# Turning attention probabilities in 32-row quarters instead of 64-row halves, with a new order of work

## Chip, cores and metric

The kernel runs on one core of a Trainium2 chip. The metric is the device time of one execution in microseconds (us), lower is better. A profiled execution gives a trace of every instruction on the engines PE (matrix products and their weight loads, PEld), DVE (vector), ACT (activations), POOL (general) and SP, which starts the transfers.

## The reference

Two layers on 32 independent graphs of 256 nodes with 256 features, in float32, all with one adjacency matrix:

```
h = relu(layernorm(x))
q, k, v = h @ Wq.T + bq, h @ Wk.T + bk, h @ Wv.T + bv        # 8 heads of 32
p = softmax(where(adj == 0, -inf, q @ k.T / sqrt(32)))        # per head, 256 x 256
x = x + concat(p @ v) @ Wo.T + bo
h = relu(layernorm(x))
x = x + deg * (h @ Wi.T + b) + adj @ (h @ Wj.T)
```

## The kernel before

A graph's 256 nodes are two tiles (t) of 128 partitions. Its 256 features, and so its 8 heads, are two chunks (c) of four heads. Float32 accuracy comes from splitting operands into a high part, written by ACT (names ending in _hi), and a low part, written by DVE (_lo; the low part of the attended values by POOL), and from three products for each pair.

Every engine has its own program: a function for each task, and a function step that lists the tasks of one step in a fixed order. pipeline calls step once for each graph; at(-3) means that the task works on the graph three behind the newest. So a graph passes through several steps, and an engine in one step works on up to five graphs. Steps 8 on run in a loop over pairs of steps, the first and last ones are written out. An engine executes its list strictly in order; tasks meet through semaphores (names ending in _ok for results read by others, _mm for PE's products).

One graph's way: statistics_1 (DVE), rsqrt_1 and norm_1 (POOL), turn_input (PE), input_hi and input_lo, project_q, project_k, project_v (PE), q_hi, k_hi, q_lo, k_lo, copy_v. Then scores for chunk 0 and 1 (PE: 24 products each, four heads side by side on 32 rows of the array). For each head row_minima (DVE, two instructions) adds the mask and finds the minimum, and exps (ACT, two activations and two accumulator reads) writes the probabilities PR and their sums. turn_probs (PE) transposes PR into PSUM, copy_probs (ACT) copies that to PT, weigh (PE) multiplies PT with V. The sums are inverted, spread and turned (denominators, turn_denominators, copy_denominators), normalise (DVE) multiplies; attended_hi (ACT), attended_lo (POOL) and project_out (PE) follow; add_input (DVE) adds the residual. The second layer is statistics_2, rsqrt_2, norm_2, turn_hidden, hidden_hi, hidden_lo, neighbours, own and aggregate (PE), with neighbours_hi, neighbours_lo, add_own and add_aggregate, and the store.

PSUM has eight banks, each of 2 x 256 columns, all shared by several results. bank_read, in front of a PE task, waits until the earlier reader of its bank is done; a tuple (pt_ok, -2, 2, 4) means: event 2 of 4 of the graph two before this one.

In turn_probs (line 647 of the profile) the 128 rows of a tile are taken in two halves of 64 rows, which use two halves of the array at once and write to two banks. A call (u) handles two heads with 16 transposes for each half; there are four calls a graph, each into its own pair of banks, and four copies. The copy puts 64-column pieces into order, so that weigh reads 256 columns in a row:

```
act.activation(PT[:, 2 * u:2 * u + 2].rearrange("p h k (t g i) -> p g (h k t) i", t=TT, g=2),
               T_ps[u].rearrange("p g h (m i) -> p g (h m) i", i=P // 2), ACT.Copy)
```

Other lines of the profile: 563 and 570 are the products by feature (Q, K) and by token (V, out, own, neighbours), 577 turn_input and turn_hidden, 625 scores, 660 weigh, 669 turn_denominators, 705 aggregate, 382 row_minima, 388 input_lo and hidden_lo, 290 exps, 299 copy_probs, 212 and 238 the powers on POOL.

## Time and profile before

| | |
|---|---|
| runs, median (lowest to highest) | 604.23 us (603.69 to 604.68) |
| profiled execution, own time / span | 603.57 / 601.3 us |
| granted PE clock, mean over the span | 0.985 |
| PE busy | 576.9 us (96%), 7600 products |
| weight loads busy | 504.6 us (84%) |
| DVE busy | 497.9 us (83%) |
| ACT busy | 510.1 us (85%) |
| POOL busy | 328.4 us (55%) |

The span goes from the first to the last instruction. Busy is the time in which at least one instruction of the engine runs; one that is busy all the time is the bound only if the others wait for it.

### The profile page before, as it was taken

The page shows a single profiled execution, that of the slowest core. Times are in us where ns is not written, and L with a number is a line of the kernel's source. Part 1 is how long each engine was busy: PE and PEld are TensorE (multiplying, and loading weights), DVE is VectorE, ACT ScalarE, POOL GpSimd, SP SyncE. Part 2 cuts the span into 40 slices and gives each one's busy share as a digit, 9 for nine tenths or more (in the row PEclk, how much of TensorE's full clock was granted, in tenths as well). Part 3 has the DMA queues.
Part 4 walks back from the last instruction along what each step waited for, and adds up shares of the span by engine and source line. Part 5 has one row for each costly group of instructions (what it writes and reads, how often), then busy time and mean ns, then how long its engine had stood idle before and what let it go on. Part 6 is the DMA issues. An engine that isn't in the chain of part 4 may idle for free.

```text
span 601.3 us, 22103 instructions
## 1 busy us (share of the span) xinstructions
PE 576.9 (96%) x7600; PEld 504.6 (84%) x7600; DVE 497.9 (83%) x1871; ACT 510.1 (85%) x1447; POOL 328.4 (55%) x293
## 2 busy tenths in 40 slices
PE   7679999999999999999999999999999999999965
PEld 7658899888889988888988888898888889988854
DVE  5878888988888898888889888888988888888841
ACT  2699888998888899888889988889998888899840
POOL 5236655556656555665645566665556666553451
PEclk9899999999999999999999999999999999999996
DMA  7110111111111101111110111111011111100110
GB/s 235 42 37 20 39 54 55 34 40 56 52 38 49 52 27 42 52 52 37 50 52 25 45 52 52 36 52 52 22 47 52 55 38 53 38 19 20 38 37 35
DMA packets 28685, 28.33 MB, mean 47 GB/s; under 512 B 1760, under 2 KB 28512, under 8 KB 28640
## 3 DMA queue, kind: packets, MB, share of 16 engines
q1 hardware_dynamic: 28640, 27.73, 14.9%
q8 instruction: 28, 0.46, 0.3%
q14 instruction: 17, 0.14, 0.1%
HBM read 19.34 MB, written 8.39 MB: 46 GB/s over the span
## 4 chain that ended last, share of the span: by engine, by line
PE 92%; DVE 3%; issue 1%; DMA 1%; ACT 1%; SPq 0%; POOL 0%; POOLq 0%; DVEq 0%
PE banks L570 31%; PE banks L563 16%; PE banks L647 12%; PE banks L660 11%; PE banks L625 10%; PE banks L577 5%; PE banks L705 5%; PE banks L669 3%; DMA adj_both<-in_adjacency 1%; ACT PR L290 1%; DVE K L393 0%; DVE SM L382 0%; DVE bn L399 0%; DVE X L495 0%; POOLq L32 0%
## 5 line engine op out<-in xcount | busy, mean ns | idle before, releaser
L290 ACT ACTIVATE PR<-SM,MN 128x256 f32<-128x256 f32 x512 | 252.9, 504 | 0.0
L382 DVE CUSTOM_DVE_ANT_0 SM<-banks,mask 128x256 f32<-128x256 f32 x512 | 185.7, 419 | 18.5 <-PE banks L625 18.4
L299 ACT ACTIVATE PT<-banks 128x1024 f32<-128x1024 f32 x128 | 124.2, 1026 | 14.9 <-PE banks L647 12.5
L256 POOL TENSOR_TENSOR X1B<-X,deg_bias 128x512 f32<-128x512 f32 x32 | 41.2, 1288 | 127.6 <-DVE X L495 127.6
L290 ACT ACTIVATION_READ_ACCUMULATOR PR<-SM,MN 128x1 f32 x512 | 100.6, 196 | 0.0
L233 POOL TENSOR_TENSOR OT<-OF,OT 128x512 fp32r<-128x512 f32 x32 | 41.3, 1290 | 98.9 <-ACT OT L336 98.9
L246 POOL TENSOR_SCALAR XN<-X,mv,rs 128x256 f32<-128x256 f32 x64 | 82.1, 1287 | 8.1 <-POOL rs L238 8.1
L647 PE MATMUL banks<-idn,PR 64*128 64x64 f32 x2048 | 79.4, 226 | 0.1
L220 POOL TENSOR_SCALAR XN<-X,mv,rs 128x256 f32<-128x256 f32 x64 | 78.7, 1237 | 0.7 <-POOL rs L212 0.7
L647 PEld LDWEIGHTS banks<-idn,PR 64*128 64x128 f32 x2048 | 69.8, 138 | 10.7 <-issue 5.7
L625 PEld LDWEIGHTS banks<-K,Q 32*128 32x128 f32 x1536 | 50.6, 186 | 22.2 <-issue 15.2
L625 PE MATMUL banks<-K,Q 32*128 32x256 f32 x1536 | 63.6, 296 | 4.9 <-issue 3.0
L660 PE MATMUL banks<-PT,V 128*32 128x256 f32 x1024 | 68.3, 385 | 0.0
L563 PEld LDWEIGHTS banks<-HT,w_q 128*128 128x128 f32 x384 | 46.7, 191 | 15.1 <-issue 15.1
L570 PE MATMUL banks<-w_v,HT 128*128 128x256 f32 x384 | 53.5, 287 | 2.4 <-DVE w_v L444 2.4
L563 PE MATMUL banks<-HT,w_q 128*128 128x256 f32 x384 | 53.1, 288 | 2.3 <-DVE HT L388 2.3
L570 PE MATMUL banks<-w_j,GT 128*128 128x256 f32 x384 | 52.2, 286 | 1.6 <-DVE GT L388 1.4
L399 DVE BATCH_NORM_STATS2 bn<-X 128x6 f32<-128x256 f32 x128 | 48.0, 417 | 5.6 <-DMA X<-in_x 4.5
L570 PE MATMUL banks<-w_o,OT 128*128 128x256 f32 x384 | 50.6, 281 | 1.4 <-issue 1.4
L570 PE MATMUL banks<-w_i,GT 128*128 128x256 f32 x384 | 51.9, 285 | 0.0
L330 ACT ACTIVATE RS<-banks 128x512 f32<-128x512 f32 x32 | 19.1, 598 | 38.4 <-PE banks L669 38.4
L570 PEld LDWEIGHTS banks<-w_j,GT 128*128 128x128 f32 x384 | 48.7, 192 | 2.9 <-DVE GT L388 2.2
(64 smaller groups left out, 1012.7 us busy)
## 6 DMA issues: line engine op xcount, KB each, us to landing
X<-in_x SPq DMA_DIRECT2D x32, 256.0 KB, 2.7
XB<-in_x SPq DMA_DIRECT2D x32, 256.0 KB, 2.9
out<-OUT SPq DMA_DIRECT2D x32, 256.0 KB, 2.1
other_raw<-in_other_weights SPq DMA_DIRECT2D x1, 1024.0 KB, 7.5
qk_raw<-in_qk_weights SPq DMA_DIRECT2D x1, 512.0 KB, 3.9
adj_both<-in_adjacency SPq DMA_DIRECT2D x1, 512.0 KB, 6.3
rows<-in_bias_rows SPq DMA_DIRECT2D x1, 384.0 KB, 9.1
idn<-in_ident SPq DMA_DIRECT2D x1, 64.0 KB, 3.8
```

The source lines that it names most:

```text
L220: last = pool.tensor_scalar(XN[p][:, t], X[p][:, t], mv1[p][:, t, 0:1], rs1[p][:, t:t + 1], ALU.subtract, ALU.mult)
L233: pool.tensor_tensor(OT[p][:, 1], OF[p][:], OT[p][:, 0].bitcast(F32), ALU.subtract).then_inc(ot_ok, 1)
L246: last = pool.tensor_scalar(XN2[p][:, t], X1[p][:, t], mv2[p][:, t, 0:1], rs2[p][:, t:t + 1], ALU.subtract, ALU.mult)
L290: last = act.activation(PR[:, h, t], SM[:, h, t], ACT.Exp, scale=-1.0, bias=MN[p][:, h, t:t + 1], accum_out=DEN[p][:, h, t:t + 1])
L299: act.activation(PT[:, 2 * u:2 * u + 2].rearrange("p h k (t g i) -> p g (h k t) i", t=TT, g=2), T_ps[u].rearrange("p g h (m i) -> p g (h m ...
L382: last = dve.tensor_tensor_reduce(out=SM[:, h, t], in0=S_ps[h][:, t], in1=mask[:, t], scale=1.0, scalar=3e38, op0=ALU.add, op1=ALU.min, ac ...
L399: last = dve.bn_stats(bn[p][:, t], src[p][:, t])
L563: last = pe.matmul(dst[:, c], w[:, u, k, P * c:P * c + P], src[:, v, k], start=(n == 0), stop=(n == FC * len(PASSES) - 1))
L570: last = pe.matmul(dst[:, t], src[:, u, k, P * t:P * t + P], w[:, v, k], start=(n == 0), stop=(n == FC * len(PASSES) - 1))
L625: last = pe.matmul(S_ps[HC * c + a][:, t], Q[p][rows_a, u, c, P * t:P * t + P], K[p][rows_a, v, c], start=(i == 0), stop=(i == len(PASSES) ...
L647: last = pe.transpose(T_ps[u][:, g, h % 2, at_col:at_col + P // 2], PR[rows_g, h, t, P * k:P * k + P], idn[rows_g, rows_g])
L660: last = pe.matmul(O_ps[HD * a:HD * a + HD, c], V[p][:, k, HD * h:HD * h + HD], PT[:, h, k], start=(k == 0), stop=(k == TT - 1))
```

## The change

Five edits:

1. turn_probs takes the 128 rows in four quarters of 32 rows, which write to four banks. A call handles a chunk of four heads (64 transposes), so there are two calls a graph; both write to banks 0 to 3.
2. copy_probs copies a chunk with two activations, two banks each, in the layout that PSUM has; weigh reads the pieces in order through its access pattern.
3. scores signals once a chunk instead of once a head.
4. The addition of 1e-5 to the variance goes from DVE (line 409) to POOL, in front of the power, with a wait for its result.
5. The order of tasks on every engine, the banks and the waits on them are laid anew; among them project_q and project_k stand one step later, project_v too.

```diff
-        S_ps = [banks[:, i] for i in (5, 0, 1, 4, 1, 2, 3, 0)]
-        T_ps = [banks[:, 4:6:1], banks[:, 0:2:1], banks[:, 6:8:1], banks[:, 2:4:1]]
+        S_ps = [banks[:, i] for i in (3, 1, 5, 0, 1, 7, 6, 3)]
+        T_ps = [banks[:, b:b + 4] for b in (0, 0)]
         HT_ps, Q_ps, K_ps, V_ps, R_ps, O_ps, Y_ps, GT_ps, MJ_ps, MI_ps, A_ps = (
-            banks[:, i] for i in (7, 7, 3, 2, 6, 6, 5, 5, 1, 4, 2))
+            banks[:, i] for i in (2, 4, 5, 6, 4, 6, 1, 7, 4, 5, 7))
...
     def rsqrt_1(n, half, p):            # rsqrt_2 alike
         pool.wait_ge(st1_ok, n + 1)
+        stand_alone(pool, pool_passed)
+        pool.tensor_scalar(ve1[p][:], mv1[p][:, :, 1], LN_EPS, None, ALU.add).then_inc(ve1_ok, 1)
+        pool.wait_ge(ve1_ok, n + 1)
         pool.tensor_tensor(rs1[p][:], ve1[p][:], minus_half[:], ALU.pow).then_inc(rs1_ok, 1)
...
+    def copy_probs(n, half, p, c):
+        wait(act, o_mm, FC * (n - 1) + c + 1)
+        act.wait_ge(t_mm, FC * n + c + 1)
+        for j in range(2):
+            last = act.activation(PT[:, c, 2 * j:2 * j + 2],
+                                  T_ps[c][:, 2 * j:2 * j + 2].rearrange("p g h n -> p g (h n)"), ACT.Copy)
+        last.then_inc(pt_ok, 1)
...
     def turn_input(n, half, p):
-        bank_read(n, ((pt_ok, -2, 2, 4),), ...)
+        bank_read(n, ((pt_ok, -2, 1, 2),), ...)
...
     def scores(n, half, p, c):          # c == 0; last.then_inc(s_mm, 1) once a chunk
-        bank_read(n, ((pt_ok, -1, 1, 4),), ...)
+        bank_read(n, ((pt_ok, -1, 1, 2), (klo_ok, 0)), ...)
...
+    def turn_probs(n, half, p, c):
+        pe.wait_ge(exp_ok, H * n + HC * (c + 1))
+        if c == 0:
+            bank_read(n, ((min_ok, 0, 7, 8), (x1_ok, -1), (ht_ok, 1)), ...)
+        elif c == 1:
+            bank_read(n, ((pt_ok, 0, 0, 2),), ...)
+        stand_alone(pe, pe_passed)
+        for m, (a, k, t) in enumerate((a, k, t) for a in range(HC) for k in range(TT) for t in range(TT)):
+            for g in range(4):
+                rows_g = slice(HD * g, HD * g + HD)
+                at_col = HD * (m % 8)
+                last = pe.transpose(T_ps[c][:, g, m // 8, at_col:at_col + HD],
+                                    PR[rows_g, HC * c + a, t, P * k:P * k + P], idn[rows_g, rows_g])
+        last.then_inc(t_mm, 1)
...
     def weigh(n, half, p, c):
-                last = pe.matmul(O_ps[HD * a:HD * a + HD, c], V[p][:, k, HD * h:HD * h + HD], PT[:, h, k],
+                last = pe.matmul(O_ps[HD * a:HD * a + HD, c].rearrange("p (t g i) -> p t g i", t=TT, g=4),
+                                 V[p][:, k, HD * h:HD * h + HD],
+                                 PT[:, c].rearrange("p g (h k t i) -> p h k t g i", h=HC, k=TT, t=TT)[:, a, k],
```

The new orders of a step (a number in parentheses is the graph, 0 the newest):

```
PE    project_v(-3) turn_probs 0(-3) project_q(-2) project_k(-2) turn_probs 1(-3) weigh 0(-3)
      turn_hidden(-4) turn_denominators(-3) turn_input(-1) scores 0(-2) weigh 1(-3) neighbours(-4)
      scores 1(-2) own(-4) project_out(-3) aggregate(-4)
ACT   exps 3..7(-3) copy_probs 0(-3) q_hi(-2) k_hi(-2) copy_probs 1(-3) hidden_hi(-4)
      copy_denominators(-3) input_hi(-1) exps 0(-2) attended_hi(-3) neighbours_hi(-4) exps 1, 2(-2)
DVE   denominators(-3) copy_v(-3) q_lo(-2) k_lo(-2) statistics_1(0) hidden_lo(-4) row_minima 0, 1(-2)
      normalise(-3) row_minima 2..5(-2) input_lo(-1) neighbours_lo(-4) row_minima 6, 7(-2)
      add_input(-3) statistics_2(-3) add_own(-4) add_aggregate(-4)
POOL  rsqrt_2(-4) norm_2(-4) rsqrt_1(0) norm_1(0) add_out_bias(-3) attended_lo(-3) add_deg_bias(-4)
SP    load_x(+3) store(-3) load_residual(+2)
```

Of the kernel before, what the change touches and what calls it, by code (L numbers as in the profile page):

```python
# [17 lines left out]
def graph_layers(nc, x, qk_weights, other_weights, biases, bias_rows, adjacency, ident, out):  # L18
# [13 lines left out]
    with ExitStack() as ctx:  # L32
# [31 lines left out]
        def two(name, shape, dt=F32):  # L64
# [19 lines left out]
        PT = sb("PT", [P, H, TT, N])  # L84
# [30 lines left out]
        dve_bn1, dve_mv1, dve_bn2, dve_mv2, dve_rd, dve_passed, pool_passed, rs1_ok, xn1_ok = (  # L115
            sem(n) for n in ("dve_bn1", "dve_mv1", "dve_bn2", "dve_mv2", "dve_rd", "dve_passed", "pool_passed", "rs1_ok", "xn1_ok"))
        xb_ok, ot_ok, rs2_ok, xn2_ok, x1b_ok, pe_passed = (
            sem(n) for n in ("xb_ok", "ot_ok", "rs2_ok", "xn2_ok", "x1b_ok", "pe_passed"))
# [48 lines left out]
        def _(sp):  # L167
# [27 lines left out]
            def step(at):  # L195
                run(store, at(-4))
                run(load_residual, at(-2))
                run(load_x, at(+3))

# [6 lines left out]
        def _(pool):  # L206
# [29 lines left out]
            def rsqrt_2(n, half, p):  # L236
                pool.wait_ge(st2_ok, n + 1)
                pool.tensor_tensor(rs2[p][:], ve2[p][:], minus_half[:], ALU.pow).then_inc(rs2_ok, 1)  # L238
# [19 lines left out]
            def step(at):  # L258
                run(rsqrt_2, at(-4))
                run(norm_2, at(-4))  # L260
                run(rsqrt_1, at(+0))
                run(add_out_bias, at(-3))
                run(norm_1, at(+0))
                run(attended_lo, at(-3))
                run(add_deg_bias, at(-3))
# [5 lines left out]
        def _(act):  # L271
# [11 lines left out]
            def exps(n, half, p, h):  # L283
                act.wait_ge(min_ok, H * n + h + 1)

                wait(act, t_mm, H * (n - 1) + 2 * (h // 2) + 2)
# [7 lines left out]
            def copy_probs(n, half, p, u):  # L294
                if u % 2 == 0:

                    wait(act, o_mm, FC * (n - 1) + u // 2 + 1)
                act.wait_ge(t_mm, H * n + 2 * u + 2)
                act.activation(PT[:, 2 * u:2 * u + 2].rearrange("p h k (t g i) -> p g (h k t) i", t=TT, g=2),  # L299
                               T_ps[u].rearrange("p g h (m i) -> p g (h m) i", i=P // 2), ACT.Copy).then_inc(pt_ok, 1)  # L300
# [7 lines left out]
            def q_hi(n, half, p):  # L308
                act.wait_ge(q_mm, n + 1)

                wait(act, s_mm, H * (n - 1))
# [4 lines left out]
            def k_hi(n, half, p):  # L316
                act.wait_ge(k_mm, n + 1)

                wait(act, s_mm, H * (n - 1))
# [30 lines left out]
            def step(at):  # L350
                run(exps, at(-3), 5)
                run(exps, at(-3), 6)
                run(exps, at(-3), 7)
                run(k_hi, at(-2))
                run(copy_probs, at(-3), 0)
                run(copy_probs, at(-3), 1)
                run(copy_probs, at(-3), 2)
                run(copy_denominators, at(-3))
                run(copy_probs, at(-3), 3)
                run(input_hi, at(-1))  # L360
                run(hidden_hi, at(-4))
# [13 lines left out]
        def _(dve):  # L375
            def row_minima(n, half, p, h):
                dve.wait_ge(s_mm, H * n + HC * (h // HC + 1))
# [9 lines left out]
            def relu_lo(dst, src, ok):  # L387
                dve.scalar_tensor_tensor(out=dst[:, 1], in0=src, scalar=0.0, in1=dst[:, 0].bitcast(F32),  # L388
# [8 lines left out]
            def statistics(n, p, src, bn, mv, ve, bn_sem, mv_sem, ok, free=None):  # L397
# [9 lines left out]
                last.then_inc(mv_sem, 1)  # L407
                dve.wait_ge(mv_sem, n + 1)
                dve.tensor_scalar(ve[p][:], mv[p][:, :, 1], LN_EPS, None, ALU.add).then_inc(ok, 1)

            def statistics_1(n, half, p, early=False):
# [5 lines left out]
                statistics(n, p, X, bn1, mv1, ve1, dve_bn1, dve_mv1, st1_ok)  # L417
# [79 lines left out]
            def statistics_2(n, half, p):  # L497
                dve.wait_ge(x1_ok, n + 1)
                statistics(n, p, X1, bn2, mv2, ve2, dve_bn2, dve_mv2, st2_ok)
# [24 lines left out]
            def step(at):  # L524
                run(denominators, at(-3))
                run(k_lo, at(-2))
                run(copy_v, at(-2))
                run(row_minima, at(-2), 0)
                run(row_minima, at(-2), 1)
                run(row_minima, at(-2), 2)  # L530
                run(input_lo, at(-1))
                run(row_minima, at(-2), 3)
                run(hidden_lo, at(-4))
                run(row_minima, at(-2), 4)
                run(normalise, at(-3))
                run(row_minima, at(-2), 5)
                run(row_minima, at(-2), 6)
                run(row_minima, at(-2), 7)
                run(statistics_1, at(+1))
                run(neighbours_lo, at(-4))  # L540
                run(q_lo, at(-1))
                run(add_own, at(-4))
                run(add_input, at(-3))
                run(statistics_2, at(-3))
                run(add_aggregate, at(-4))
# [5 lines left out]
        def _(pe):  # L551
# [35 lines left out]
            def turn_input(n, half, p):  # L587
                pe.wait_ge(xn1_ok, n + 1)
                bank_read(n, ((pt_ok, -2, 2, 4),), ((ht_ok, -1), (qlo_ok, -1)))
                turn(HT_ps, XN[p], ht_mm)  # L590

            def project_q(n, half, p):
# [3 lines left out]
                bank_read(n, ((ht_ok, 0),), ((pt_ok, -2, 2, 4), (qlo_ok, -1)))  # L596
                by_feature(Q_ps, wq, HT[p], q_mm)

            def project_k(n, half, p):
# [3 lines left out]
                bank_read(n, ((min_ok, -1, 6, 8),), ((klo_ok, -1), (pt_ok, -2, 3, 4)))  # L603
                by_feature(K_ps, wk, HT[p], k_mm)

            def project_v(n, half, p):
# [3 lines left out]
                bank_read(n, ((out_ok, -3),), ((min_ok, -1, 5, 8), (pt_ok, -2, 3, 4), (v_ok, -1)))  # L610
                by_token(V_ps, HT[p], wv, v_mm)

            def scores(n, half, p, c):
# [3 lines left out]
                if c == 0:  # L617
                    bank_read(n, ((pt_ok, -1, 1, 4),), ((gt_ok, -3), (mib_ok, -3), (min_ok, -1, 0, 8), (min_ok, -1, 1, 8), (min_ok, -1, 2, 8), (min_ok, -1, 3, 8), (min_ok, -1, 4, 8), (min_ok, -1, 7, 8), (mj_ok, -3), (x1_ok, -2)))
                else:
                    bank_read(n, ((min_ok, 0, 2, 8), (pt_ok, -1, 3, 4)), ((klo_ok, 0), (min_ok, -1, 4, 8), (min_ok, -1, 5, 8), (min_ok, -1, 6, 8), (min_ok, -1, 7, 8), (mj_ok, -3), (out_ok, -3), (pt_ok, -1, 1, 4), (v_ok, 0)))  # L620
                for t in range(TT):
                    for i, (u, v) in enumerate(PASSES):
                        for a in range(HC):
# [3 lines left out]
                            if t == TT - 1 and i == len(PASSES) - 1:  # L627
                                last.then_inc(s_mm, 1)

            def turn_probs(n, half, p, u):  # L630
                pe.wait_ge(exp_ok, H * n + 2 * u + 2)
                if u == 0:
                    bank_read(n, ((mib_ok, -2), (x1_ok, -1)), ((gt_ok, -2), (min_ok, 0, 0, 8), (min_ok, 0, 3, 8), (pt_ok, -1, 0, 4)))
                elif u == 1:
                    bank_read(n, ((min_ok, 0, 7, 8), (mj_ok, -2)), ((min_ok, 0, 1, 8), (min_ok, 0, 2, 8), (min_ok, 0, 4, 8), (pt_ok, -1, 1, 4)))
                elif u == 2:
                    bank_read(n, ((of_ok, -1), (qlo_ok, 1)), ((ht_ok, 1), (pt_ok, -1, 2, 4), (r_ok, -1)))
                elif u == 3:
                    bank_read(n, ((v_ok, 1), (klo_ok, 1)), ((min_ok, 0, 5, 8), (min_ok, 0, 6, 8), (out_ok, -2), (pt_ok, -1, 3, 4)))
                stand_alone(pe, pe_passed)  # L640
                for h in (2 * u, 2 * u + 1):
                    for k in range(TT):
                        for t in range(TT):
                            for g in range(2):
                                rows_g = slice(P // 2 * g, P // 2 * g + P // 2)
                                at_col = P // 2 * (TT * k + t)
                                last = pe.transpose(T_ps[u][:, g, h % 2, at_col:at_col + P // 2],  # L647
                                                    PR[rows_g, h, t, P * k:P * k + P], idn[rows_g, rows_g])
                                if (h % 2, k, t) == (1, TT - 1, TT - 1):
                                    last.then_inc(t_mm, 1)  # L650

            def weigh(n, half, p, c):
                pe.wait_ge(pt_ok, H // 2 * n + 2 * (c + 1))
                if c == 0:
                    pe.wait_ge(v_ok, n + 1)
                    bank_read(n, ((r_ok, 0),), ((of_ok, -1), (pt_ok, 0, 2, 4)))
# [107 lines left out]
```

## Rows read from the trace of the kernel before

**Rows 1.** Windows: PE, PEld, DVE, ACT, POOL busy us (instructions), PE clock, transfers.

```profile
54.30:545.01 490.71, 490.69 (x6609) 429.20 (x6608) 427.18 (x1620) 441.92 (x1261) 284.76 (x251) 1.00 0.15 45
```

**Rows 2.** Timeline of PE: start us, us, line, tiles, products.

```profile
54.30 1.07 PE L660 MATMUL banks<-PT,V 128*32 128x256 f32 x16
...
299.81 1.07 PE L660 MATMUL banks<-PT,V 128*32 128x256 f32 x16
300.81 0.98 PE L625 MATMUL banks<-K,Q 32*128 32x256 f32 x24
...
302.73 1.63 PE L563 MATMUL banks<-HT,w_q 128*128 128x256 f32 x12
304.19 1.58 PE L570 MATMUL banks<-w_j,GT 128*128 128x256 f32 x12
305.61 1.59 PE L570 MATMUL banks<-w_i,GT 128*128 128x256 f32 x12
...
308.45 1.54 PE L563 MATMUL banks<-HT,w_k 128*128 128x256 f32 x12
309.83 1.10 PE L705 MATMUL banks<-MJ,adjT_r 128*128 128x256 f32 x8
310.87 1.71 PE L647 MATMUL banks<-idn,PR 64*128 64x64 f32 x48
312.50 1.68 PE L570 MATMUL banks<-w_v,HT 128*128 128x256 f32 x12
314.12 0.98 PE L625 MATMUL banks<-K,Q 32*128 32x256 f32 x24
315.03 0.66 PE L669 MATMUL banks<-idn,RDX 128*128 128x128 f32 x4
315.62 0.71 PE L647 MATMUL banks<-idn,PR 64*128 64x64 f32 x16
316.26 1.09 PE L577 MATMUL banks<-idn,XN 128*128 128x128 f32 x8
317.28 1.07 PE L660 MATMUL banks<-PT,V 128*32 128x256 f32 x16
...
328.33 1.90 PE L647 MATMUL banks<-idn,PR 64*128 64x64 f32 x48
...
545.01 1.07 PE L660 MATMUL banks<-PT,V 128*32 128x256 f32 x16
```

**Rows 3.** Weight loads under way in short windows: us, busy us (loads), clock.

```profile
315.03:315.08 0.05, 0.05 (x1) 1.00 0.23 82
315.03:315.09 0.06, 0.06 (x2) 1.00 0.29 102
310.86:310.92 0.06, 0.06 (x2) 1.00 0.00 0
310.86:310.93 0.07, 0.07 (x4) 1.00 0.00 0
314.11:314.13 0.02, 0.02 (x4) 1.00 0.42 154
```

**Rows 4.** Timeline of ACT, three copies in a row.

```profile
311.71 2.86 ACT L299 ACTIVATE PT<-banks 128x1024 f32<-128x1024 f32 x3 [0.46 <-PE banks L647]
```

**Rows 5.** Timeline: minima on DVE, and PE's first load behind DVE.

```profile
315.46 0.43 DVE L382 CUSTOM_DVE_ANT_0 SM<-banks,mask 128x256 f32<-128x256 f32 x1 [0.55 <-PE banks L625]
...
316.15 0.42 DVE L382 CUSTOM_DVE_ANT_0 SM<-banks,mask 128x256 f32<-128x256 f32 x1
...
11.33 0.68 DVE L388 SCALAR_TENSOR_TENSOR HT<-banks,HT 128x512 fp32r<-128x512 f32 x1
12.12 0.30 PEld L563 LDWEIGHTS banks<-HT,w_q 128*128 128x128 f32 x2 [2.54 <-issue]
```

**Rows 6.** Groups of instructions by line on POOL, 128x2 elements.

```profile
L212 POOL TENSOR_TENSOR rs<-ve,minus_half 128x2 f32<-128x2 f32 x32 | 22.9, 716 | 18.1 <-DVE ve L409 18.1
...
L207 POOL MEMSET minus_half<- 128x2 f32 x1 | 0.1, 99 | 0.3 <-POOLq L757 0.3
```

More of the change, by code:

```diff
@@ L114, in graph_layers @@
             sem(n) for n in ("min_ok", "rd_ok", "of_ok", "x1_ok", "st2_ok", "gt_ok", "mj_ok", "mib_ok", "out_ok"))
[L115 to L118, printed above, removed]
+        dve_bn1, dve_bn2, dve_rd, dve_passed, pool_passed, rs1_ok, xn1_ok, xb_ok, ot_ok = (
+            sem(n) for n in ("dve_bn1", "dve_bn2", "dve_rd", "dve_passed", "pool_passed", "rs1_ok", "xn1_ok", "xb_ok", "ot_ok"))
+        rs2_ok, xn2_ok, x1b_ok, pe_passed, ve1_ok, ve2_ok = (
+            sem(n) for n in ("rs2_ok", "xn2_ok", "x1b_ok", "pe_passed", "ve1_ok", "ve2_ok"))
         x_loaded = [sem(f"x_loaded_{i}") for i in range(2)]
@@ L195, in step @@
             def step(at):
-                run(store, at(-4))
-                run(load_residual, at(-2))
                 run(load_x, at(+3))
+                run(store, at(-3))
+                run(load_residual, at(+2))
             pipeline(sp, step)
@@ L237, in rsqrt_2 @@
                 pool.wait_ge(st2_ok, n + 1)
+                stand_alone(pool, pool_passed)
+                pool.tensor_scalar(ve2[p][:], mv2[p][:, :, 1], LN_EPS, None, ALU.add).then_inc(ve2_ok, 1)
+                pool.wait_ge(ve2_ok, n + 1)
                 pool.tensor_tensor(rs2[p][:], ve2[p][:], minus_half[:], ALU.pow).then_inc(rs2_ok, 1)
@@ L261, in step @@
                 run(rsqrt_1, at(+0))
+                run(norm_1, at(+0))
                 run(add_out_bias, at(-3))
-                run(norm_1, at(+0))
                 run(attended_lo, at(-3))
-                run(add_deg_bias, at(-3))
+                run(add_deg_bias, at(-4))
             pipeline(pool, step)
@@ L284, in exps @@
                 act.wait_ge(min_ok, H * n + h + 1)
-                wait(act, t_mm, H * (n - 1) + 2 * (h // 2) + 2)
+                wait(act, t_mm, FC * (n - 1) + h // HC + 1)
                 if h == 0:
@@ L309, in q_hi @@
                 act.wait_ge(q_mm, n + 1)
-                wait(act, s_mm, H * (n - 1))
+                wait(act, s_mm, FC * (n - 1))
                 for c in range(FC):
@@ L317, in k_hi @@
                 act.wait_ge(k_mm, n + 1)
-                wait(act, s_mm, H * (n - 1))
+                wait(act, s_mm, FC * (n - 1))
                 for c in range(FC):
@@ L350, in step @@
             def step(at):
+                run(exps, at(-3), 3)
+                run(exps, at(-3), 4)
                 run(exps, at(-3), 5)
@@ L385, in row_minima, with relu_lo @@
                 last.then_inc(min_ok, 1)
[L387 to L388 removed]
+            def relu_lo(dst, src, ok, view=lambda a: a):
+                dve.scalar_tensor_tensor(out=view(dst[:, 1]), in0=src, scalar=0.0, in1=view(dst[:, 0]).bitcast(F32),
                                          op0=ALU.max, op1=ALU.subtract).then_inc(ok, 1)
@@ L395, in biased_lo, with statistics @@
                 last.then_inc(ok, 1)
-            def statistics(n, p, src, bn, mv, ve, bn_sem, mv_sem, ok, free=None):
+            def statistics(n, p, src, bn, mv, bn_sem, ok, free=None):
                 for t in range(TT):
@@ L406, in statistics @@
                     last = dve.bn_aggr(mv[p][:, t], bn[p][:, t])
-                last.then_inc(mv_sem, 1)
-                dve.wait_ge(mv_sem, n + 1)
-                dve.tensor_scalar(ve[p][:], mv[p][:, :, 1], LN_EPS, None, ALU.add).then_inc(ok, 1)
+                last.then_inc(ok, 1)
             def statistics_1(n, half, p, early=False):
@@ L416, in statistics_1 @@
                 wait(dve, xn1_ok, n - 1)
-                statistics(n, p, X, bn1, mv1, ve1, dve_bn1, dve_mv1, st1_ok)
+                statistics(n, p, X, bn1, mv1, dve_bn1, st1_ok)
             dve.memset(zeros[:], 0.0).then_inc(zeros_set, 1)
@@ L498, in statistics_2 @@
                 dve.wait_ge(x1_ok, n + 1)
-                statistics(n, p, X1, bn2, mv2, ve2, dve_bn2, dve_mv2, st2_ok)
+                statistics(n, p, X1, bn2, mv2, dve_bn2, st2_ok)
             def hidden_lo(n, half, p):
@@ L525, in step @@
                 run(denominators, at(-3))
+                run(copy_v, at(-3))
+                run(q_lo, at(-2))
                 run(k_lo, at(-2))
-                run(copy_v, at(-2))
+                run(statistics_1, at(+0))
+                run(hidden_lo, at(-4))
                 run(row_minima, at(-2), 0)
                 run(row_minima, at(-2), 1)
+                run(normalise, at(-3))
                 run(row_minima, at(-2), 2)
+                run(row_minima, at(-2), 3)
+                run(row_minima, at(-2), 4)
+                run(row_minima, at(-2), 5)
                 run(input_lo, at(-1))
[L532 to L536, printed above, removed]
+                run(neighbours_lo, at(-4))
                 run(row_minima, at(-2), 6)
                 run(row_minima, at(-2), 7)
[L539 to L542, printed above, removed]
                 run(add_input, at(-3))
                 run(statistics_2, at(-3))
+                run(add_own, at(-4))
                 run(add_aggregate, at(-4))
@@ L626, in scores @@
                                              start=(i == 0), stop=(i == len(PASSES) - 1))
[L627 to L639, printed above, removed]
-                stand_alone(pe, pe_passed)
[L641 to L650, printed above, removed]
@@ L709, in step @@
             def step(at):
-                run(turn_probs, at(-3), 2)
-                run(project_v, at(-2))
-                run(scores, at(-2), 0)
-                run(turn_denominators, at(-3))
-                run(turn_probs, at(-3), 3)
-                run(turn_input, at(-1))
-                run(turn_hidden, at(-4))
-                run(weigh, at(-3), 0)
+                run(project_v, at(-3))
+                run(turn_probs, at(-3), 0)
+                run(project_q, at(-2))
+                run(project_k, at(-2))
+                run(turn_probs, at(-3), 1)
+                run(weigh, at(-3), 0)
+                run(turn_hidden, at(-4))
+                run(turn_denominators, at(-3))
+                run(turn_input, at(-1))
+                run(scores, at(-2), 0)
+                run(weigh, at(-3), 1)
+                run(neighbours, at(-4))
                 run(scores, at(-2), 1)
-                run(weigh, at(-3), 1)
-                run(project_q, at(-1))
-                run(neighbours, at(-4))
                 run(own, at(-4))
                 run(project_out, at(-3))
-                run(project_k, at(-1))
                 run(aggregate, at(-4))
-                run(turn_probs, at(-2), 0)
-                run(turn_probs, at(-2), 1)
             pipeline(pe, step)
```

56 lines of the change are left out of this document (25 added, 31 removed).

## The prediction

> **What bounds the kernel now.** I read the page first, where PE is the busiest engine, then the busy time by windows, then PE's timeline over one graph, and last the other engines where PE's new order leans on them. A busy PE need not be a bound, so I asked for the stretch from the first product with V of graph 1, at 54.30, to that of graph 29, at 545.01 [rows 2]: in its 490.71 us PE is idle for 0.02 us, at a granted clock of 1.00, the 2.4 GHz level, while ACT has 441.92, DVE 427.18 and POOL 284.76 us of work [rows 1]. So nothing but PE's own list sets the pace: 490.71 / 28 = 17.53 us a graph. ACT needs 15.8 us of it and DVE 15.3.
>
> PE's list for one graph, from 299.81 to 317.28, is 17.47 us [rows 2]: two V products of 1.00, two chunks of scores of 0.91, Q 1.46, neighbours 1.42, own and out together 2.84, K 1.38, aggregate 1.04, V 1.62, denominators 0.59, hidden and input turns 1.02, and the turned probabilities 1.63 + 0.64 = 2.27 us for 64 transposes. In every second graph the 48-transpose stretch takes 0.19 longer (1.90 against 1.71, the loop's end lies in it), hence the mean of 17.53.
>
> **The transposes: does a quarter cost less than a half?** Instructions go from 64 a graph to 128, four side by side where two were, so 32 groups become 32 groups. The length of a group decides. Pairs follow each other at 62 ns: 24 in 1.63 us less the 0.15 until another tile shape can start. A group loads weights of 128 columns and streams 64 columns of the identity; after the change it loads 128 columns and streams 32. Which half of it sets 62 ns? At the head of a stretch the first two loads are alone: the first pair starts by 310.87, the second only after 310.92 and by 310.93, so 60 ns or so apart; for full 128-row transposes the second follows after 50 to 60 ns [rows 3]. So loading 128 columns takes nearly the whole 62 ns by itself, whether over 64 or 128 rows, and the change does not shorten it. I take 62 ns a group, and the two stretches of 16 groups cost 2 x (16 x 0.062 + 0.14) = 2.26 us against 2.27: nothing gained.
>
> The Trainium skill ("TensorE: Matmul & The Clock Gate", LDWEIGHTS) says that a load of 32 rows by 128 columns takes as long as one of 128 by 128, which speaks against this change; the trace agrees for 64 and 128 rows. Its formula there gives 107 ns for 128 columns; by that the pairs of before could not follow at 62 ns, so the row decides.
>
> Bounds of this cost: below, the streaming alone, 32/64 of the pair's time or some 31 to 35 ns a group, -0.86 us a graph. Above, the rate at which instructions get out. A group has eight instead of four. The densest stretch shown, 24 loads and 24 products of scores in 0.71 of their 0.91 us, is one per 15 ns, and that only proves that one per 15 ns is possible; at that rate a group takes 118 ns, +1.8 us a graph. But the scores' first four loads, and the products after them, all start within 20 ns [rows 3], so I take no limit that matters.
>
> **Tile shapes.** Each change of shape costs PE a gap of 0.1 us and the first load. I count ten such changes round the old order and ten round the new one. PE's sum stays 17.47 us. The loop's end now falls between aggregate and V, long instructions of one shape under which it hides, so the 0.06 us a graph goes.
>
> **The copies.** Still four activations of 128x1024 a graph, 1.03 us each and 0.92 from start to start [rows 4]; that their output was in strides before cost nothing against the 1024 elements, so laying them as they lie gains nothing. The products now read the turned probabilities in runs of 32 columns with a step between. No row shows such a read: at least 0, at most a doubling of two stretches of 1.00, +2 us a graph. I take 0: within a run the columns still lie next to each other.
>
> **What the new order makes PE wait for.** The order is followed round with the durations above. Two waits don't fit.
>
> *First, the second copy.* All transposes now write banks 0 to 3. The input turn writes bank 2 and, in the changed code, waits until chunk 1 is copied; the next scores wait for that too. From the start of that second stretch of transposes: its last group at 0.99; the copy begins 0.32 after it (before, 311.71, 0.35 after the last pair of its first half, less 0.03 for the shorter stream) at 1.31; two copies 0.92 + 1.03 end it at 3.26; PE reacts within 0.11 (DVE's 11.33 + 0.68 to the load at 12.12 [rows 5]): 3.37. PE has until then its transposes 1.13, the products of chunk 0 1.00, hidden and denominators, eight transposes, 0.93: 3.06. It idles 0.31 and pays the first load, 0.05: **0.36 us a graph**. Before, the nearest such demand was that of the first scores at 314.12 on the second of three copies from 311.71 on, done at 313.65: 0.4 to spare.
>
> *Second, the low half of the neighbours.* Aggregate waits for neighbours_lo, which on DVE now stands behind minima 4 and 5 and input_lo; minima 4 needs the second chunk of scores. From its start: minima begin at 1.29 (1.34 in 314.12 to 315.46, less an estimated 0.05 since one instruction and not four now signals) [rows 2, 5]; two heads at 0.69; the two low halves 0.68 each, less 0.08 that neighbours on DVE overlap; 0.11 to PE: 4.06. PE has scores 0.91, own and out 2.84: 3.75. It idles **0.31 us a graph**. DVE itself is ready in time: counted from the first chunk's start it has done four heads and normalise at 1.29 + 4 x 0.69 + 0.6 = 4.65, and the second chunk, behind scores 0.91, products 1.00 and neighbours 1.62 (as V between two shapes), is there at 3.53 + 1.29 = 4.82.
>
> The two lie in separate pieces of PE's list, so they add: 17.47 + 0.36 + 0.31 = 18.14 us a graph, +0.61 on 17.53.
>
> **The rest.** DVE loses two additions of 1e-5 a graph, 0.3 us that no one waits for in the middle. POOL gets them, 128x2 elements: between 0.10 (a fill of that size) and 0.72 (the power of that size) [rows 6]; I take 0.6, being nearer in kind to the second. POOL has 10.2 us of work a graph now [rows 1], so 11.4 still fit. The chain from k_lo over statistics, norm, residual add and attended_lo to PE's out product gets longer by it; if it came late, the wait would fall into the same piece of PE's list as the second one and add only what exceeds that. SP's store now stands ahead of the residual load and behind load_x, and each waits for a later step; by the waits a load still issues some graph before its use, so I cost it at nothing; if a load came late, statistics would stall DVE, which has 2.2 us to spare. The ring over ACT (scores, minima, exponentials, two copies, transposes) has 15.8 us of ACT's work in 18.1 and stays hidden by this.
>
> **Sum.** Thirty intervals of +0.61 are +18.3. At the ends, by estimate: the last chunk is copied in two pieces (+0.9), POOL's addition lies in the open (+0.6), the first graph's scores no longer stand behind V (-0.5): +1.0. Against the profiled execution's own 603.6 us (span 601.3 and 2.3 around it; the median of the runs is 0.6 higher) this gives 622.9: **623 us**, slower by 3.1%.
>
> **Rivals.**
> *The transposes get faster (the other side).* If a quarter's load is quicker than a half's, 35 ns a group takes 0.86 off: 18.14 - 0.86 = 17.28, -0.25 on 17.53, over 30 graphs -7.5, +1 at the ends: 597. It decides from about 41 ns downward, where 32 x 21 ns pay for both waits. Against it stands the 60 ns of a load alone [rows 3].
>
> *The transposes get slower.* With a limit on instructions of 100 ns a group, +1.22 a graph: 660; at 118, 677. A step in the products' reads would lie here as well. The pairs' 31 ns per product speak neither way.
> The skill's same page states a floor of about 25 ns from product to product, however small: 100 ns a group; the trace's scores, which start closer than this within a group, contradict it as a floor for products side by side.
>
> *One wait is hidden.* If the copies start or the minima arrive 0.3 sooner than I have it, one stays: 17.47 + 0.33 = 17.80, 613.
>
> *Neither.* 17.47 and the ends: 603, no change that can be told.
>
> **Chances and range.** Both waits (616 to 632) 0.49; one of them (606 to 616) 0.17; slower transposes or products (above 632) 0.16; no change 0.05; faster 0.13. A measurement of this kernel can tell about 0.2% from no change; so faster 0.13, same 0.05, slower 0.82. The range goes from 600, into the faster case, to 650, a limit at some 88 ns a group.
>
> **What the profile after would show.** Right: transposes in groups of four at 62 ns, two stretches of 1.1 us; a hole of 0.3 in PE ahead of the input turn, released by the copy on ACT, and one ahead of aggregate, released by DVE's neighbours_lo; a graph every 18.1 us. Wrong: stretches of 0.7 or 1.7 us, products with V over 1.0 us, or a PE without holes.

## The result and the profile after

The changed kernel takes **624.63 us** (median of 4, 623.59 to 625.06) against 604.45 (603.69 to 605.21) of the kernel before, timed beside it: ratio 1.0324, 95% interval 1.0293 to 1.0356, 20.2 us more. The profiled spans are 623.2 and 601.3 us, 21.9 apart.

Lines have moved: 643 turns the probabilities (647 before), 655 weigh, 566 and 573 the projections, 580 both turns, 628 scores, 664 denominators, 700 aggregate, 387 minima, 305 copies. PE's timeline over one graph of after answers to [rows 2]:

```profile
299.16 1.20 PE L700 MATMUL banks<-MJ,adjT_r 128*128 128x256 f32 x8
300.19 1.58 PE L573 MATMUL banks<-w_v,HT 128*128 128x256 f32 x12
301.70 1.19 PE L643 MATMUL banks<-idn,PR 32*128 32x32 f32 x64
302.82 1.63 PE L566 MATMUL banks<-HT,w_q 128*128 128x256 f32 x12
304.29 1.52 PE L566 MATMUL banks<-HT,w_k 128*128 128x256 f32 x12
305.74 1.19 PE L643 MATMUL banks<-idn,PR 32*128 32x32 f32 x64
306.87 1.07 PE L655 MATMUL banks<-PT,V 128*32 128x256 f32 x16
307.87 0.65 PE L580 MATMUL banks<-idn,XN 128*128 128x128 f32 x4
308.36 0.60 PE L664 MATMUL banks<-idn,RDX 128*128 128x128 f32 x4
308.98 0.66 PE L580 MATMUL banks<-idn,XN 128*128 128x128 f32 x4
309.57 0.98 PE L628 MATMUL banks<-K,Q 32*128 32x256 f32 x24
310.48 1.07 PE L655 MATMUL banks<-PT,V 128*32 128x256 f32 x16
311.48 1.69 PE L573 MATMUL banks<-w_j,GT 128*128 128x256 f32 x12
313.10 0.98 PE L628 MATMUL banks<-K,Q 32*128 32x256 f32 x24
314.01 1.70 PE L573 MATMUL banks<-w_i,GT 128*128 128x256 f32 x12
315.54 1.54 PE L573 MATMUL banks<-w_o,OT 128*128 128x256 f32 x12
317.18 1.20 PE L700 MATMUL banks<-MJ,adjT_r 128*128 128x256 f32 x8
```

A graph takes 18.02 us where it took 17.47. The two stretches of 64 transposes cost 1.12 and 1.13 from start to start, 2.25 together as the 64 pairwise ones did; weigh still takes 1.00. What is new are two holes. They are to be read in the starts, since the row of a product lasts past the moment at which another can start: from denominators (308.36) to the input turn 0.62, and from out (315.54) to aggregate 1.64; where nothing is waited for these are 0.43 and 1.37, as E1 and E2 will show. Timelines of after around each show what ended them:

```profile
306.99 1.94 ACT L305 ACTIVATE PT<-banks 128x1024 f32<-128x1024 f32 x2 [0.30 <-PE banks L643]
...
308.98 0.42 PEld L580 LDWEIGHTS banks<-idn,XN 128*128 128x128 f32 x4 [0.26 <-ACT PT L305]
...
315.76 0.69 DVE L393 SCALAR_TENSOR_TENSOR HT<-banks,HT 128x512 fp32r<-128x512 f32 x1
...
316.37 0.68 DVE L510 TENSOR_TENSOR MJ<-banks,MJ 128x512 fp32r<-128x512 f32 x1
...
317.17 0.41 PEld L700 LDWEIGHTS banks<-MJ,adjT_r 128*128 128x128 f32 x3 [0.29 <-issue]
```

The copy of chunk 1 ends at 308.93, the input turn's loads start at 308.98. The low half of the neighbours ends at 317.05, aggregate's loads start at 317.17. The last row names "issue", not DVE: the wait is an instruction of PE's queue ahead of the load, and one has to look for what ended just before. Line 393 is input_lo, which stands in DVE's list ahead of the low half of the neighbours (line 510).

For the whole I take the stretch from the scores of the third graph to those of the last, 29 graphs, by windows (columns as in [rows 1]), first of before, then of after:

```profile
51.11:559.31 508.20, 508.15 (x6844) 444.52 (x6844) 441.02 (x1672) 457.98 (x1306) 293.45 (x259) 1.00 0.14 44
```

```profile
56.96:580.61 523.65, 519.55 (x8696) 447.04 (x8696) 441.73 (x1616) 463.69 (x1305) 303.21 (x315) 1.00 0.14 44
```

Of the 21.9 us, 15.45 lie in these 29 graphs (0.53 each: 18.06 against 17.52), 5.85 ahead of them (56.96 against 51.11), and 0.60 behind (42.59 against 41.99). So over a quarter of the loss lies in the ends. How it is split between start and end depends on the task by whose starts one counts: by the starts of neighbours, which in the new order come sooner behind a graph's scores, 0.23 lie ahead of the first (58.91 against 58.68) and 6.5 behind the 29th. The windows of the first and last 60 us, of before and then of after, do not hang on such a choice:

```profile
0.00:60.00 60.00, 47.68 (x556) 41.58 (x557) 43.43 (x169) 41.36 (x117) 26.25 (x28) 0.94 0.26 83
541.30:601.30 60.00, 47.94 (x574) 41.26 (x572) 35.12 (x118) 35.00 (x94) 22.31 (x19) 0.91 0.10 32
```

```profile
0.00:60.00 60.00, 44.03 (x633) 38.58 (x634) 37.42 (x138) 38.30 (x103) 24.90 (x32) 0.89 0.24 79
563.20:623.20 60.00, 47.74 (x663) 40.57 (x656) 33.98 (x114) 32.19 (x89) 21.54 (x21) 0.89 0.08 28
```

At the start PE idles for 16.0 us where it idled for 12.3, and the granted clock is lower too; at the end only the clock is lower. The groups of the page for copies and POOL's new addition:

```profile
L305 ACT ACTIVATE PT<-banks 128x1024 f32<-128x1024 f32 x128 | 124.2, 1023 | 14.8 <-PE banks L643 14.7
...
L213 POOL TENSOR_SCALAR ve<-mv 128x2 f32<-128x2 f32 x32 | 7.3, 229 | 100.8 <-DVE mv L411 100.8
```

### The profile page after: what moved, and what is told of

It reads as the page before. It is cut to its first block, busy times and chain, and to the rows that moved or that the text cites. A ratio compares the mean times of both kernels' runs of the same rounds, so it can differ in the third digit from the quotient of the medians.

```text
span 623.2 us, 26106 instructions
## 1 busy us (share of the span) xinstructions
PE 591.2 (95%) x9648; PEld 509.2 (82%) x9648; DVE 497.3 (80%) x1807; ACT 517.7 (83%) x1447; POOL 339.7 (55%) x357
## 4 chain that ended last, share of the span: by engine, by line
PE 91%; DVE 2%; issue 2%; ACT 2%; POOL 2%; DMA 0%; POOLq 0%; DVEq 0%; ACTq 0%
PE banks L573 31%; PE banks L566 15%; PE banks L643 11%; PE banks L655 10%; PE banks L628 9%; PE banks L580 6%; PE banks L700 6%; PE banks L664 2%; ACT PR L296 1%; POOL XN L223 1%; DVE bn L404 0%; DVE SM L387 0%; DMA X<-in_x 0%; POOLq L32 0%; ACT PT L305 0%
## 5 line engine op out<-in xcount | busy, mean ns | idle before, releaser
L296 ACT ACTIVATION_READ_ACCUMULATOR PR<-SM,MN 128x1 f32 x512 | 96.9, 189 | 0.0
L223 POOL TENSOR_SCALAR XN<-X,mv,rs 128x256 f32<-128x256 f32 x64 | 79.6, 1254 | 8.6 <-POOL rs L215 8.6
L252 POOL TENSOR_SCALAR XN<-X,mv,rs 128x256 f32<-128x256 f32 x64 | 78.3, 1233 | 8.6 <-POOL rs L244 8.6
L643 PE MATMUL banks<-idn,PR 32*128 32x32 f32 x4096 | 77.4, 224 | 2.4 <-ACT PT L305 2.3
L643 PEld LDWEIGHTS banks<-idn,PR 32*128 32x128 f32 x4096 | 70.3, 138 | 10.9 <-issue 2.8
L242 POOL TENSOR_SCALAR ve<-mv 128x2 f32<-128x2 f32 x32 | 7.3, 229 | 129.6 <-DVE mv L411 129.6
L655 PE MATMUL banks<-PT,V 128*32 128x256 f32 x1024 | 70.0, 392 | 0.0
L213 POOL TENSOR_SCALAR ve<-mv 128x2 f32<-128x2 f32 x32 | 7.3, 229 | 100.8 <-DVE mv L411 100.8
L573 PE MATMUL banks<-w_j,GT 128*128 128x256 f32 x384 | 55.3, 294 | 1.4 <-DVE GT L393 1.4
L573 PE MATMUL banks<-w_i,GT 128*128 128x256 f32 x384 | 54.4, 291 | 0.0
L573 PEld LDWEIGHTS banks<-w_v,HT 128*128 128x128 f32 x384 | 49.2, 194 | 3.6 <-issue 3.6
L393 DVE SCALAR_TENSOR_TENSOR GT<-banks,GT 128x512 fp32r<-128x512 f32 x32 | 22.1, 691 | 37.2 <-ACT GT L349 37.2
```

The lines of the kernel that those rows point to most:

```text
L223: last = pool.tensor_scalar(XN[p][:, t], X[p][:, t], mv1[p][:, t, 0:1], rs1[p][:, t:t + 1], ALU.subtract, ALU.mult)
L252: last = pool.tensor_scalar(XN2[p][:, t], X1[p][:, t], mv2[p][:, t, 0:1], rs2[p][:, t:t + 1], ALU.subtract, ALU.mult)
L296: last = act.activation(PR[:, h, t], SM[:, h, t], ACT.Exp, scale=-1.0, bias=MN[p][:, h, t:t + 1], accum_out=DEN[p][:, h, t:t + 1])
L573: last = pe.matmul(dst[:, t], src[:, u, k, P * t:P * t + P], w[:, v, k], start=(n == 0), stop=(n == FC * len(PASSES) - 1))
L643: last = pe.transpose(T_ps[c][:, g, m // 8, at_col:at_col + HD], PR[rows_g, HC * c + a, t, P * k:P * k + P], idn[rows_g, rows_g])
L655: last = pe.matmul(O_ps[HD * a:HD * a + HD, c].rearrange("p (t g i) -> p t g i", t=TT, g=4), V[p][:, k, HD * h:HD * h + HD], PT[:, c].rear ...
```

## The experiments

Each is an edit of the kernel after. "Graph" is the mean of 28, from the first product of neighbours of the first graph to that of the 29th, and "ends" is the span less these 28. E5 and E6 are single executions.

| | graph | ends | span | median | ratio to before (95%) |
|---|---|---|---|---|---|
| before | 17.53 | 110.6 | 601.3 | | |
| after | 18.07 | 117.4 | 623.2 | 624.63 | 1.0324 (1.0293 to 1.0356) |
| E1 copies reversed | 17.77 | 116.7 | 614.3 | 616.69 | 1.0202 (1.0137 to 1.0266) |
| E2 minima's order | 17.82 | 121.3 | 620.3 | 619.88 | 1.0240 (1.0171 to 1.0309) |
| E3 both | 17.55 | 116.6 | 608.0 | 611.46 | 1.0136 (1.0081 to 1.0192) |
| E4 halves | 18.08 | 116.3 | 622.4 | 624.94 | 1.0352 (1.0300 to 1.0404) |
| E5 two quarters | 18.11 | 118.7 | 625.8 | 627.6 | |
| E6 64 columns | 17.19 | 114.2 | 595.5 | 597.4 | |
| E7 both, and the start | 17.57 | 114.5 | 606.6 | 610.70 | 1.0093 (1.0066 to 1.0121) |

The kernel before took 603.77 beside E1 to E4 and 604.47 beside E5 to E7.

### E1: the first wait alone

The two copies of a chunk in reverse order, each with a signal, so that banks 2 and 3 are free first and the input turn, which writes bank 2, waits for the first copy only.

```diff
-for j in range(2):
-    last = act.activation(PT[:, c, 2 * j:2 * j + 2], ...)
-last.then_inc(pt_ok, 1)
+for j in (1, 0):
+    act.activation(PT[:, c, 2 * j:2 * j + 2], ...).then_inc(pt_ok, 1)
...
-bank_read(n, ((pt_ok, -2, 1, 2),), ...)        # turn_input
+bank_read(n, ((pt_ok, -2, 2, 4),), ...)
```

> The two copies of a chunk in the other order (banks 2 and 3 first), each with a signal of its own; the input turn, which writes bank 2, waits for the first copy alone. Theory of two waits on PE's list (0.24 us a graph ahead of the input turn, 0.32 ahead of aggregate, as the changed kernel's trace has them): the first goes, a graph takes 17.78 us instead of 18.02, and 30 graphs give 624.6 - 7.3 = 617 us; the hole ahead of aggregate stays at 0.32. Rival, that a ring over ACT paces the changed kernel and the holes on PE are only where its slack shows: PE waits elsewhere, 624 us. Rival, that the 128 small transposes cost the time: 624 us as well.

616.69 (612.87 to 617.82), as expected. PE's timeline of E1:

```profile
305.05 0.60 PE L664 MATMUL banks<-idn,RDX 128*128 128x128 f32 x4
305.48 0.60 PE L580 MATMUL banks<-idn,XN 128*128 128x128 f32 x4
306.01 0.98 PE L628 MATMUL banks<-K,Q 32*128 32x256 f32 x24
...
311.99 1.60 PE L573 MATMUL banks<-w_o,OT 128*128 128x256 f32 x12
313.62 1.21 PE L700 MATMUL banks<-MJ,adjT_r 128*128 128x256 f32 x8
```

From denominators to the input turn it is 0.43 and not 0.62; out to aggregate stays at 1.63. This graph takes 17.78 (295.84 to 313.62 for the starts of aggregate): the first wait costs 0.24.

### E2: the second wait alone

```diff
 run(row_minima, at(-2), 4)
-run(row_minima, at(-2), 5)
-run(input_lo, at(-1))
 run(neighbours_lo, at(-4))
+run(row_minima, at(-2), 5)
 run(row_minima, at(-2), 6)
 run(row_minima, at(-2), 7)
+run(input_lo, at(-1))
```

> DVE's order alone: neighbours_lo behind the fifth head's minima instead of behind the sixth's and input_lo, and input_lo behind the eighth's. Theory of two waits: aggregate has its input at 3.4 us after the second scores' start, PE comes to it at 3.74, so the 0.32 us go: 17.70 us a graph, 624.6 - 9.7 = 615 us; the hole ahead of the input turn stays. Rival, ring over ACT or small transposes: 624 us.

The mechanism came as expected, the total did not: 619.88, with runs from 615.16 to 622.14. DVE and PE in the timeline of E2:

```profile
315.87 0.69 DVE L510 TENSOR_TENSOR MJ<-banks,MJ 128x512 fp32r<-128x512 f32 x1
...
316.34 1.54 PE L573 MATMUL banks<-w_o,OT 128*128 128x256 f32 x12
317.71 0.52 PE L700 MATMUL banks<-MJ,adjT_r 128*128 128x256 f32 x3
```

Out to aggregate is 1.37, and this graph 17.66 (300.05 to 317.71): the second wait costs 0.36. But others in the same run take 17.77, the first and last few about 18.0 as after, and the profiled start is 4 us later still (last section). Where a part is given back can be read in the starts. In the first and last few graphs out to aggregate was 1.50 in after, so there was less to gain. And in a graph of 17.77 the 0.10 lies in Q and K, without a hole. The same task in two graphs that follow each other:

```profile
303.62 1.63 PE L566 MATMUL banks<-HT,w_q 128*128 128x256 f32 x12
...
321.28 1.68 PE L566 MATMUL banks<-HT,w_q 128*128 128x256 f32 x12
```

Its products follow each other at 113 ns in the first and at 118 ns in the second, K's likewise; in the 28 graphs Q runs at the slower pace 21 times in E2 and 7 times in after. So E2 shows what ends the wait, and its price; what sets the pace of Q and K stays open.

### E3: both

> Both edits. Theory of two waits: PE without holes, 17.45 us a graph, 624.6 - 17 = 607.5 us, within 1% of the kernel before and not faster than it, since the changed kernel's first graph starts 3 us later. Rival, that a third wait stands close behind: more than 612 us, with a new hole on PE. Rival, small transposes cost the time: above 620 us.

The graph is 17.55, that of before within 0.02, so the two waits are all that the graphs in the middle lost. By the means of the table they add up: E1 saves 0.30, E2 0.25, E3 0.52. The prices read in single graphs would promise 17.42 (18.02 - 0.24 - 0.36); most of the 0.13 between is the slower pace of Q and K (22 of 28 graphs), the rest lies in out, which runs at the slower pace in 11 graphs and in most now starts only about 0.2 behind the end of attended_lo, where after had 0.42. The time is 611.46 and misses the expected 607.5: the ends, 116.6 us against 110.6, had been taken as nearly equal, and they are not.

### E4: halves again, in the new order and banks

Two halves of 64 rows where four quarters were, 64 transposes a graph instead of 128, still four heads in a stretch over banks 0 to 3.

```diff
-for g in range(4):
-    rows_g = slice(HD * g, HD * g + HD)
-    last = pe.transpose(T_ps[c][:, g, m // 8, at_col:at_col + HD], ...)
+for g in range(2):
+    rows_g = slice(P // 2 * g, P // 2 * g + P // 2)
+    last = pe.transpose(T_ps[c][:, 2 * g + a // 2, a % 2, at_col:at_col + P // 2], ...)
```

> The changed kernel with its order, banks and two copies a chunk, but the transposes in two halves of 64 rows as before (64 instead of 128 a graph, two banks for each half). Theory, a group lasts 62 ns for two halves as for four quarters: two stretches of 1.12 us, 18.02 us a graph, 624.6 us within 1.5. Rival, that the quarters cost more by their number of instructions: some us faster. Rival, that they were a gain the new order ate up: slower, 630 us and more.

Confirmed: 624.94, and the stretch 1.14 us (302.04 to 303.18) with half the instructions:

```profile
302.04 1.21 PE L643 MATMUL banks<-idn,PR 64*128 64x64 f32 x32
303.18 1.65 PE L566 MATMUL banks<-HT,w_q 128*128 128x256 f32 x12
```

So nothing of the loss, and no gain, comes from quarters; it comes with the other edits, and in the middle, by E1 to E3, with the order and the banks.

### E5 and E6: what the 62 ns of a group are

```diff
-for g in range(4):
+for g in (0, 2):                                # E5
...
-last = pe.transpose(T_ps[c][:, g, m // 8, at_col:at_col + HD],              # E6
-                    PR[rows_g, HC * c + a, t, P * k:P * k + P], ...)
+last = pe.transpose(T_ps[c][:P // 2, g, m // 8, at_col:at_col + HD],
+                    PR[rows_g, HC * c + a, t, P * k:P * k + P // 2], ...)
```

> The kernel after with the transposes of two of the four quarters (0 and 2) left out, so that half of the probabilities are not turned; everything else, loads and copies too, as it was. The trace of halves against quarters (64 against 128 transposes a graph, stretch 1.14 against 1.12 us) has already ruled out a fixed price for an instruction. Three theories of the 62 ns of a group are left. Theory A, of the prediction: the load of 128 columns lasts about that long, and loads of different quarters run side by side, so a group of two lasts as long as one of four: stretch 1.12 us, time 624. Theory B: loads of different quarters go one after the other, 15.5 ns each, so a group of two takes half: stretch about 0.6 us, one us less of TensorE in each graph. Theory C: the group's price is the turn from products to the next loads and back, whatever is in it: 1.12 us, as A.

> The kernel after, each transpose loading 64 instead of 128 columns, so that half of the probabilities are not turned (partitions 64 to 127 of the turned banks are left as they were); 128 transposes a graph as before. Theory A (load by columns, quarters side by side): a group falls towards half, 30 to 40 ns, stretch 0.6 to 0.7 us, 0.8 to 1.0 us less of TensorE in each graph. Theory B (loads one after the other, by what they carry): the same fall. Theory C (price of the turn between loads and products): the group stays at 62 ns, stretch 1.12 us, time 624. With the run of two quarters: A is 1.12 there and about 0.65 here, B short in both, C long in both.

The edit of E5 keeps quarters 0 and 2 and leaves 1 and 3 out, not 0 and 2 as expected above; for the argument, that half are left out, it is the same. PE's timeline, first of E5, then of E6:

```profile
305.44 1.18 PE L643 MATMUL banks<-idn,PR 32*128 32x32 f32 x32
306.55 1.69 PE L566 MATMUL banks<-HT,w_q 128*128 128x256 f32 x12
```

```profile
306.80 0.72 PE L643 MATMUL banks<-idn,PR 32*64 32x32 f32 x64
307.45 1.65 PE L566 MATMUL banks<-HT,w_q 128*128 128x256 f32 x12
```

Half of the instructions with the columns kept: 1.11 us, nothing saved. All of the instructions with half the columns: 0.65 us, 0.88 less on the graph. Theory A holds: the columns loaded set the group, and loads in different row quarters run side by side. (With the columns loaded E6 also halves the partitions to which a product writes. No run parts the two; that it is the load rests on the loads of [rows 3], 60 ns apart.) Of the columns the Trainium skill says the same ("TensorE: Matmul & The Clock Gate", LDWEIGHTS: the time goes by columns, not by rows), and E4 to E6 agree. Its formula there, 107 ns for 128 columns, does not fit the 62 ns. Nor does the Trainium skill's floor of about 25 ns from product to product (same page, "Wait — 56ns, not 53.3ns?") hold side by side: in E6 64 products take 0.65 us, 10 ns each. E6 is below the kernel before only because it turns half of the probabilities.

### E7: the start

E3, with the low halves of four weights moved behind the first graph's minima on DVE.

```diff
 def k_lo(n, half, p):
-    if is_first(n):
-        other_weights_lo()
...
 def row_minima(n, half, p, h):
+    if is_first(n) and h == HC - 1:
+        other_weights_lo(slice(0, 1))
+    if is_first(n) and h == H - 1:
+        other_weights_lo(slice(1, 4))
+        degree_bias()
```

> Both waits of the kernel after mended (as in the run of both orders), and the start changed: the low parts of the four other weights and the degrees' bias, which stand ahead of the first graph's minima on VectorE (3.0 us), follow them, the one that V needs after the first four minima. Theory: what the run of both orders still had over the kernel before (611.5 against 603.8, with a steady graph of 17.55 against 17.53 us) is the ramp of the first two graphs, where TensorE stands for 9 us after the first scores and comes back at the lower clock. Then the first V begins 2 to 3 us earlier, the steady graph stays at 17.55, and the time falls by 2 to 4 us to 607.5 to 609.5. Rival: the ramp is held by transfers, or by work further on (exponentials, copies, the second graph's scores behind the turn of the first), and the time stays within 1 us of 611.5.

PE's timeline of the start, first of E3, then of E7 (whose lines are seven higher: 635 scores, 580 V):

```profile
18.62 0.98 PE L628 MATMUL banks<-K,Q 32*128 32x256 f32 x24 [1.49 <-DVE K L398]
24.09 1.66 PE L628 MATMUL banks<-K,Q 32*128 32x256 f32 x24 [4.48 <-DVE MN L387]
28.44 2.90 PE L573 MATMUL banks<-w_v,HT 128*128 128x256 f32 x12 [2.69 <-DVE MN L387]
...
39.12 0.98 PE L628 MATMUL banks<-K,Q 32*128 32x256 f32 x24 [0.17 <-ACT PT L305]
```

```profile
18.73 0.98 PE L635 MATMUL banks<-K,Q 32*128 32x256 f32 x24 [1.50 <-DVE K L403]
21.45 0.98 PE L635 MATMUL banks<-K,Q 32*128 32x256 f32 x24 [1.74 <-DVE MN L387]
25.64 2.90 PE L580 MATMUL banks<-w_v,HT 128*128 128x256 f32 x12 [3.20 <-DVE MN L387]
...
36.91 0.98 PE L635 MATMUL banks<-K,Q 32*128 32x256 f32 x24 [0.17 <-ACT PT L305]
```

PE's first long wait falls from 4.48 to 1.74, V begins 2.8 earlier, the second graph's scores 2.2 earlier, and the ends fall from 116.6 to 114.5. The expected mechanism is there at the expected size, but the median falls by 0.8 only (610.70; runs from 606.92 to 611.45), so by the time the rival's figure fits as well, and a gain of 2 us is not shown in the time. The runs differ by the clock: E7's at a mean granted clock of 0.980 took 606.92, the five at 0.969 took 610.79 to 611.45. At equal clock E7 is faster at 0.969 (E3's two: 612.63 and 613.16) and not at 0.975 (610.62 and 610.45 against E3's 609.94).

No version that turns all the probabilities beat the kernel before.

## Why the prediction was right, and where its terms were off

Forecast 623 with both waits; 624.63 measured, and both waits are there, each behind the instruction named and each removable alone (E1, E2). The mechanism was right; that the total came within 2 us is partly luck, as the terms show.

- **Transposes.** A group was to last 62 ns with the load of 128 columns as the reason, the two stretches 2.26 us: 2.25, and E4 to E6 bear the reason out. The rival of 35 ns a group would have needed fewer columns, which is E6 (597); the rivals by issue fall with E6's 0.65 us for 128 instructions.
- **Products and copies** at no cost: weigh 1.00, a copy 1.023 us.
- **First wait**: 0.36 forecast, 0.24 found. The copies began 1.25 after the start of the stretch, not 1.31, and PE's loads followed their end within 0.05, not 0.11.
- **Second wait**: 0.31 forecast, 0.36 found. From the second scores' start to aggregate's loads it was to take 4.06 and takes 4.07 (313.10 to 317.17); 0.26 of the price lies ahead of aggregate, 0.10 in aggregate, whose first load nothing covers.
- **A graph**: +0.61 forecast, +0.53 found, so 15.45 over 29 graphs (18.3 had been reckoned over 30).
- **POOL's addition**: 0.6 taken, 0.229 found, without effect in the middle as said.
- **The ends** are the term that was mis-sized most: +1.0 forecast, +6.45 found. The step said that the first graph's scores no longer stand behind V, -0.5. They do begin earlier (17.21 against 20.4 before), but their minima wait for DVE's weights: shown by E7, worth 2.2 us to the second graph's scores. From there to the third graph's scores is 18.4 us in after (38.56 to 56.96) and 15.6 before (35.48 to 51.11). Windows of these stretches, of before and then of after, and PE's two long waits in that of after:

```profile
35.48:51.11 15.63, 13.56 (x200) 11.18 (x201) 12.80 (x53) 14.65 (x44) 5.17 (x5) 1.00 0.12 35
```

```profile
38.56:56.96 18.40, 15.52 (x269) 13.20 (x268) 12.89 (x52) 15.53 (x45) 9.59 (x11) 0.91 0.10 31
...
41.97 0.98 PE L628 MATMUL banks<-K,Q 32*128 32x256 f32 x24 [1.40 <-DVE MN L387]
44.18 2.69 PE L573 MATMUL banks<-w_o,OT 128*128 128x256 f32 x12 [1.22 <-POOL OT L236]
```

PE is idle for 2.9 us there against 2.1, and runs at the lower level for a part of it: by these rows the clock (0.91 of 18.4 us) is worth about 1.7 us, an estimate, and the idle time 0.8. At the end PE is as idle as before, and the clock is lower. These parts are read from rows, not shown: no run removes them, and why the clock falls there is open.

So the sum of the profiled execution, 19.3, was 2.6 under the 21.9 found, from two errors of opposite sign: -2.9 in the graphs, +5.4 in the ends. The total alone would have hidden them. One small slip: by its own sum the upper end of the range, 650, is a limit at 90 ns a group, not 88.

## What to carry to other kernels

Cutting a transpose into smaller row pieces side by side saves nothing if each piece still loads all the columns; ask first whether the load or the stream sets the pace. On an engine without slack, a new order is priced by its waits: follow the list round with measured durations and look at each wait for the last instruction in front of it on the other engine. Price the first and last graphs by the same walk; a fixed sum for "the ends" was the weakest term here.

## What the runs showed of the hardware that was not expected

The start costs twice, by its idle time and by the clock. Windows of E3 and then of E7 (PE clock is the third number from the end):

```profile
20.00:40.00 20.00, 13.04 (x236) 11.46 (x236) 12.77 (x53) 14.53 (x43) 4.33 (x6) 0.74 0.00 1
```

```profile
20.00:40.00 20.00, 13.16 (x252) 10.93 (x252) 14.98 (x60) 15.70 (x47) 6.29 (x8) 0.83 0.01 2
```

Behind PE's waits V takes 2.90 us where it takes 1.58 in the middle: the lower level, 1.2 GHz, against 2.4 GHz. The mean granted clock over the span differs from run to run of one kernel: E2's four runs lie at 0.981, 0.975, 0.967 and 0.966 and take 615.16, 618.29, 622.14 and 621.46 us, while the runs of after all lie at 0.977 or 0.978 and within 1.5 us. In E2's profiled run (0.967) the clock of 20 to 40 us is 0.57, in that of after 0.74; where the other runs lost theirs is not on record. So small changes to the start can't be told by few runs here.

The full products (128 x 128 x 256) have two paces at a granted clock of 1.00, about 113 and 118 ns apart. In the 28 graphs of the middle Q and K run at the faster one every time in E4 and at the slower one every time in E5. The two tasks differ by 0.1 us a graph, some 3 us in all, as much as an edit under test; no run shows what sets the pace.
